# Most of a last projection moved from a stage of its own into the loop of transforms before it

### What is the reference?

```python
x1 = _c1x1(x, conv1_w)                      # x: group norm of layer 0's sum, 192 -> 48 channels
x_0, x_05, x_1 = (x1[:, :C0], x1[:, C0:C1 - C0], x1[:, C1 - C0:C1])     # 16 channels each
Fre = _frft2d(x_05.astype(C64), angle)      # fractional transform of rows and columns
mag, pha = (jnp.abs(Fre), jnp.angle(Fre))
mag_out = _c1x1(_c3x3(mag * mask1, mag_s_w, mag_s_b) * mask1 + _c1x1(mag * mask2, mag_f_w, mag_f_b) * mask2, mag_w, mag_b)
pha_out = _c1x1(pha, pha_w, pha_b)
Fre_out = jax.lax.complex(mag_out * jnp.cos(pha_out), mag_out * jnp.sin(pha_out))
ifrft = jnp.abs(_frft2d(Fre_out, -angle))
...                                         # x_1: rfft2, abs and angle, two 1x1, irfft2
return _c1x1(jnp.concatenate([x_0o, ifrft, x_1o], axis=1), conv2_w)     # 48 -> 192 channels
# and around it: x = x + _L1_conv_ref(_gn(x), ...)
```

### What does the change do?

The first 104 of 128 blocks of 1,024 pixels (images 0 to 5, and half of image 6) are projected and added inside `layer1_planes`. A block takes two pairs of products: output channels 0 to 127 for both halves of the block, and then channels 128 to 191 for both halves, one in each half of the array's columns; each half of the block sits in its own 64 rows of the array. Three additions of DVE follow. PE and DVE take a block at set points of the steps: ten in the mixing and the inverse part of a turn, six in the next forward part, two to three turns behind the forward transform of that image. Four buffers are filled and stored by GpSimd's DMA queue, five loads and three stores a block. To make room, the products of the mixing write to two PSUM banks and not four, and the polar form works in three planes and not four. `layer1_out` keeps the remaining 12 chunks of 2,048 pixels.

```diff
--- before.py
+++ after.py
-def layer1_out(nc, y, cat, w2T, out, nb):
+def layer1_out(nc, y, cat, w2T, out, chunks):
...
-                with sp.Fori(0, nb) as b:
-                    with sp.Fori(0, per // 2) as i:
-                        for q in range(2):
-                            sp.wait_ge(summed, b * (8 * per) + (i * 16 + 8 * q - 8) + SEED)
-                            sp.dma_start(cin[q][0:C1], catv[:, b, bass.ds((i * 2 + q) * px, px)]).then_inc(c_in[q], 16)
-                            sp.dma_start(yin[q][:], yv[:, b, :, bass.ds((i * 2 + q) * px, px)]).then_inc(y_in[q], 16)
+                for n, (b, k) in enumerate(chunks):
+                    q = n % 2
+                    sp.wait_ge(summed, 8 * n - 8 + SEED)
+                    sp.dma_start(cin[q][0:C1], catv[:, b, k * px:(k + 1) * px]).then_inc(c_in[q], 16)
+                    sp.dma_start(yin[q][:], yv[:, b, :, k * px:(k + 1) * px]).then_inc(y_in[q], 16)
...
-def layer1_planes(nc, x1, cat, consts, mixes, biases, mask, scratch, nb):
+def layer1_planes(nc, x1, cat, consts, mixes, biases, mask, scratch, y, w2T, out, nb):
...
+    C1 = cat.shape[1]
+    HI = P // 2
+    BLOCK = 8 * SIDE
+    PART = BLOCK // 2
+    BLOCKS = SIDE * SIDE // BLOCK
...
-        t = sb("t", [P, 4, ALL])
+        t = sb("t", [P, 3, ALL])
...
-        ps_c = [ctx.enter_context(nc.psum_tensor(f"ps_c{q}", [P, 512], F32)) for q in range(4)]
+        ps_c = [ctx.enter_context(nc.psum_tensor(f"ps_c{q}", [P, 512], F32)) for q in range(2)]
+        ps_o = [ctx.enter_context(nc.psum_tensor(f"ps_d{q}", [P, PART], F32)) for q in range(2)]
+        w2o = sb("w2o", [HI + C1, 2 * HALF])
+        oy = [sb(f"by{q}", [P, BLOCK + PART]) for q in range(4)]
+        oc = [sb(f"bc{q}", [HI + C1, PART]) for q in range(4)]
...
+        ON_MIXED = {0: 0, 2: 1}
+        ON_INVERSE = {1: 2, 5: 3, 9: 4, 13: 5, 17: 6, 21: 7, 25: 8, 29: 9}
+        ON_FORWARD = {3: 10, 8: 11, 13: 12, 18: 13, 23: 14, 28: 15}
+        ON_LAST = {n: k - 2 for n, k in ON_INVERSE.items()}
+        LATER = 2
         def turns(forward, mixed, inverse, angles, eng):
-            forward(0, 0, None)
-            angles(None, 0)
-            forward(1, 32, None)
-            mixed(0, 1)
-            inverse(None, 0, 1)
-            with eng.Fori(1, nb - 1) as i:
-                forward(i + 1, i * 64, i - 1)
-                mixed(i, i + 1)
-                inverse(i - 1, i * 64 + 32, i + 1)
-            angles(nb - 2, None)
-            mixed(nb - 1, None)
-            inverse(nb - 2, (nb - 1) * 64, None)
-            angles(nb - 1, None)
-            inverse(nb - 1, (nb - 1) * 64 + 32, None)
+            forward(0, 0, None, None)
+            angles(None, 0, None)
+            forward(1, 32, None, None)
+            mixed(0, 1, None)
+            inverse(None, 0, 1, None)
+            forward(2, 64, 0, None)
+            mixed(1, 2, None)
+            inverse(0, 96, 2, None)
+            forward(3, 128, 1, None)
+            mixed(2, 3, 0)
+            inverse(1, 160, 3, 0)
+            with eng.Fori(3, nb - 1) as i:
+                forward(i + 1, i * 64, i - 1, i - 3)
+                mixed(i, i + 1, i - 2)
+                inverse(i - 1, i * 64 + 32, i + 1, i - 2)
+            angles(nb - 2, None, nb - 4)
+            mixed(nb - 1, None, nb - 3)
+            inverse(nb - 2, (nb - 1) * 64, None, nb - 3)
+            angles(nb - 1, None, nb - 3)
+            inverse(nb - 1, (nb - 1) * 64 + 32, None, nb - 2, ON_LAST)
...
+        parts = ((slice(0, P), slice(0, P), slice(0, BLOCK), 0),
+                 (slice(P, P + HI), slice(0, HI), slice(BLOCK, BLOCK + PART), 0),
+                 (slice(P, P + HI), slice(HI, P), slice(BLOCK, BLOCK + PART), PART))
...
+            @block.gpsimd
+            def _(pool):
+                for at in (0, HI):
+                    pool.dma_start(w2o[at:at + C1], w2T[0:C1, :]).then_inc(o_const, 16)
+                def load_block(m, k, q):
+                    px = k * BLOCK
+                    for ch, at, cols, lo in parts:
+                        pool.dma_start(oy[q][at, cols], yv[ch, m, px + lo:px + lo + cols.stop - cols.start]).then_inc(o_y[q], 16)
+                    pool.dma_start(oc[q][0:C1, :], catv[:, m, px:px + PART]).then_inc(o_c[q], 16)
+                    pool.dma_start(oc[q][HI:HI + C1, :], catv[:, m, px + PART:px + BLOCK]).then_inc(o_c[q], 16)
+                def store_block(m, k, q):
+                    px = k * BLOCK
+                    pool.wait_ge(o_added, m * (3 * BLOCKS) + (3 * k + 3 + SEED))
+                    pool.sem_inc(o_turn, 1)
+                    for ch, at, cols, lo in parts:
+                        pool.dma_start(ov[ch, m, px + lo:px + lo + cols.stop - cols.start], oy[q][at, cols]).then_inc(o_stored[q], 16)
+                def image(m, some, ahead):
+                    for k in some:
+                        store_block(m, k, k % 4)
+                        if k + 3 - BLOCKS >= ahead:
+                            continue
+                        if not (isinstance(m, int) and m == 0 and k == 0):
+                            pool.wait_ge(o_stored[(k + 3) % 4], m * (12 * BLOCKS) + 48 * ((k + 3) // 4))
+                            pool.sem_inc(o_turn, 1)
+                        if k + 3 == BLOCKS:
+                            pool.wait_ge(cat_out, m * 16 + 48)
+                            pool.sem_inc(o_turn, 1)
+                        load_block(m + (k + 3) // BLOCKS, (k + 3) % BLOCKS, (k + 3) % 4)
+                pool.wait_ge(cat_out, 32)
+                pool.sem_inc(o_turn, 1)
+                for k in range(3):
+                    load_block(0, k, k)
+                image(0, range(BLOCKS), 3)
+                with pool.Fori(1, nb - 2) as m:
+                    image(m, range(BLOCKS), 3)
+                image(nb - 2, range(BLOCKS // 2), -BLOCKS // 2)
+                for q in range(4):
+                    pool.wait_ge(o_stored[q], (nb - 2) * (12 * BLOCKS) + 48 * 2)
             @block.tensor
             def _(pe):
-                for s in (pass1, pass2, mix_mm):
+                for s in (pass1, pass2, mix_mm, o_mm):
                     pe.sem_inc(s, SEED)
                 pe.wait_ge(const_in, 16 * 9)
-                def transform(base, first, second):
+                pe.wait_ge(o_const, 32)
+                def block_first(m, k):
+                    q = k % 4
+                    pe.wait_ge(o_c[q], m * (8 * BLOCKS) + (32 * (k // 4) + 32))
+                    pe.wait_ge(o_added, m * (3 * BLOCKS) + (3 * k + SEED))
+                    pe.sem_inc(o_pe, 1)
+                    for h in range(2):
+                        mm = nc.tensor.matmul(ps_o[h][:], w2o[HI * h:HI * h + C1, 0:P], oc[q][HI * h:HI * h + C1, :], start=True, stop=True)
+                    mm.then_inc(o_mm, 1)
+                def block_second(m, k):
+                    q = k % 4
+                    pe.wait_ge(o_added, m * (3 * BLOCKS) + (3 * k + 1 + SEED))
+                    pe.sem_inc(o_pe, 1)
+                    for h in range(2):
+                        mm = nc.tensor.matmul(ps_o[0][HI * h:HI * h + HI, :], w2o[HI * h:HI * h + C1, P:P + HI], oc[q][HI * h:HI * h + C1, :], start=True, stop=True, skip_group_check=True)
+                    mm.then_inc(o_mm, 1)
...
+                def between_steps(n, m, points):
+                    if m is not None:
+                        if n in points:
+                            block_first(m, points[n])
+                        if n - LATER in points:
+                            block_second(m, points[n - LATER])
...
-                        pe.wait_ge(mix_ev, i * GROUPS + (n - 3 + SEED))
+                        pe.wait_ge(mix_ev, i * GROUPS + (n - 1 + SEED))
...
-                            mm = nc.tensor.matmul(ps_c[n % 4][:, 0:cols], mix[:, w, :], src, start=(k == 0), stop=(k == len(products) - 1))
+                            mm = nc.tensor.matmul(ps_c[n % 2][:, 0:cols], mix[:, w, :], src, start=(k == 0), stop=(k == len(products) - 1))
...
+                        if m is not None:
+                            if j in ON_MIXED:
+                                block_first(m, ON_MIXED[j])
+                            if j - 1 in ON_MIXED:
+                                block_second(m, ON_MIXED[j - 1])
...
-                    nc.scalar.activation(t[:, 1, :], t[:, 3, :], ACT.Arctan).then_inc(pol_a, 1)
+                    nc.scalar.activation(t[:, 1, :], t[:, 1, :], ACT.Arctan).then_inc(pol_a, 1)
...
-                        mark(v.tensor_tensor(t3, t0, t1, ALU.min))
+                        mark(v.tensor_tensor(t1, t0, t1, ALU.min))
...
-                        mark(v.tensor_tensor(t0, t1, t0, ALU.is_gt))
+                        mark(v.tensor_tensor(t0, t2, t0, ALU.is_gt))
...
+                def add_first(m, k):
+                    q = k % 4
+                    dve.wait_ge(o_y[q], m * (12 * BLOCKS) + (48 * (k // 4) + 48))
+                    dve.wait_ge(o_mm, m * (2 * BLOCKS) + (2 * k + 1 + SEED))
```

(125 more changed lines are left out.)

8 lines of the change are left out of this document (4 added, 4 removed).

### Where does the old version spend its time?

One profiled execution on the slowest core, in us unless ns is written; L12 is line 12 of the kernel. 1 busy time (PEld: TensorE's weight loads), 2 busy tenths in 40 slices (PEclk: granted clock), 3 DMA queues, 4 the chain that ended last, 5 costly groups with the idle time before them and its releaser, 6 DMA issues. The chain is left out here.

```text
span 8331.0 us, 211248 instructions
## 1 busy us (share of the span) xinstructions
PE 6700.5 (80%) x86718; PEld 3521.8 (42%) x86718; DVE 2809.0 (34%) x4866; ACT 2277.2 (27%) x4814; POOL 1143.7 (14%) x2116
## 2 busy tenths in 40 slices
PE   0299898989988989889989899996664888775777
PEld 0144444444444444444444444452123566553222
DVE  7522222222222222222222222220006776753444
ACT  0133332333332333233323233331112444431000
POOL 0022221222222222222222122220000000000000
PEclk9999999989999999999999999997776999987888
DMA  8698988988989898889888899997972443543999
GB/s 341 212 221 209 222 197 217 219 201 216 222 205 215 215 211 218 212 206 219 214 217 205 214 222 213 231 228 204 249 194 59 104 116 90 115 101 108 348 345 338
DMA packets 1082414, 1727.17 MB, mean 207 GB/s; under 512 B 198045, under 2 KB 858318, under 8 KB 1033422
## 3 DMA queue, kind: packets, MB, share of 16 engines
q1 hardware_dynamic: 957646, 1313.15, 63.2%
q0 software_dynamic: 100352, 274.89, 12.3%
q10 hardware_dynamic: 23552, 125.85, 4.3%
HBM read 600.54 MB, written 293.86 MB: 107 GB/s over the span
## 5 line engine op out<-in xcount | busy, mean ns | idle before, releaser
L475 PE MATMUL ps_cv<-pa,mats 32*32 32x260 f32 x67584 | 1690.7, 400 | 456.1 <-issue 322.4
L407 POOL DMA_DIRECT2D gp<-gq x2112 | 1143.5, 561 | 4498.5 <-DVE gq L682 3843.7
L499 PE MATMUL ps_out<-gp,wout 128*128 128x256 f32 (+1 forms) x8448 | 1529.0, 387 | 69.2 <-issue 68.5
L682 DVE TENSOR_TENSOR gq<-ps_cv,gq 128x260 f32<-128x260 f32 (+1 forms) x2176 | 754.8, 410 | 2244.1 <-PE ps_cv L475 2236.5
L475 PEld LDWEIGHTS ps_cv<-pa,mats 32*32 32x32 f32 x67584 | 882.1, 105 | 1344.4 <-issue 1126.3
L499 PEld LDWEIGHTS ps_out<-gp,wout 128*128 128x128 f32 (+1 forms) x8448 | 1065.7, 164 | 522.7 <-issue 302.0
L450 PE MATMUL ps_in<-xs,wcur 128*128 128x512 f32 x2048 | 1129.3, 675 | 28.8 <-DVE bcur L724 24.5
L586 ACT ACTIVATE gq<-ps_cv 128x260 f32<-128x260 f32 (+1 forms) x2176 | 645.7, 383 | 1553.0 <-PE ps_cv L475 1541.2
L563 ACT ACTIVATE ha<-ps_in,bcur 128x512 f32<-128x512 f32 x1024 | 651.9, 689 | 1253.6 <-PE ps_in L453 1253.6
L696 DVE TENSOR_TENSOR xr<-ps_out,xr 128x512 f32<-128x512 f32 (+2 forms) x400 | 270.5, 676 | 1708.7 <-PE ps_out L499 1697.2
L959 PE MATMUL ps_o<-oc,w 96*96 96x512 f32 x1024 | 524.9, 673 | 148.5 <-DMA oc<-cat_scratch 112.4
(11 more groups left out here) (147 smaller groups left out, 3642.5 us busy)
## 6 DMA issues: line engine op xcount, KB each, us to landing
pa<-ha SPq DMA_DIRECT2D x2048, 130.0 KB
gp<-gq POOLq DMA_DIRECT2D x2048, 130.0 KB
pa<-ha SPq DMA_DIRECT2D x2048, 129.5 KB
st_x<-x SPq DMA_DIRECT2D x32, 3072.0 KB, 10.0
yin<-y_scratch SPq DMA_DIRECT2D x64, 1536.0 KB, 9.3
oy<-y_scratch SPq DMA_DIRECT2D x64, 1536.0 KB, 14.6
out<-oo ACTq DMA_DIRECT2D x64, 1536.0 KB, 13.8
xs<-x SPq DMA_DIRECT2D x128, 512.0 KB
```

What stands on the lines that cost most here:

```text
L407: pool.dma_start(gp[q][:, 2 * c + n, pos, 0:w], gq[pos:P:4, c, 4 * n:4 * n + 4, 0:w]).then_inc(g_in[c], 16)
L475: mm = nc.tensor.matmul(ps_cv[i][B * j:B * j + B, 0:w], mats[B * i:B * i + B, dr, 8 * k + u, :], pa[B * i:B * i + B, k, u, dr * W:dr * W + w],
L499: mm = nc.tensor.matmul(out[at, lo * n:(lo + 1) * n].rearrange("p (r qy w) -> p r qy w", qy=1 if tail else 2, w=PC), wout[:, a, P:P + Q] i ...
L682: ins = nc.vector.tensor_tensor(g, ps_cv[i][:, 0:w], g, ALU.mult)
```

### What were the times without the change?

| | value |
|---|---|
| median of three runs | 8336.22 us (8323.74 to 8355.0) |
| the profiled execution: its own time, its span | 8332.79 us, 8331.0 us |
| first product of the transforms (L1208) begins | 6205.6 us |
| last stage: first chain piece in it, first product (L959) | 7658.05 us, 7668.7 us |
| busy over the span: PE, DVE, ACT, POOL | 80%, 34%, 27%, 14% |

### What did the forecast say?

The last stage was taken as bound by its transfers, DMA engines busy throughout at 347 GB/s. The terms -525 + 195 + 60 + 20 + 40 = -210 us gave 8,125 us, 8 times in 10 between 8,010 and 8,260 us.

### Did it help?

Change in run time: -2.3%.

The changed kernel takes 8147.75 us (median of four, 8112.85 to 8164.82) against 8329.98 us before: ratio 0.9772, 95% interval 0.9748 to 0.9796, so 2.3% faster and close to the forecast 8,125 us. The profiled execution took 8112.85 us.

A forecast was written before the change was run, and what follows sets the result against it.

The forecast's parts named there:

- A chunk's price: Last stage: each chunk takes 622 / 61, about 10.1 us, and nothing overlaps it.
- chunks off the last stage: Last stage: 12 of 64 chunks stay, so about 52 x 10.1 = 525 us leave the path.
- PE's products of 104 blocks, partly free in the tail: Transforms: 104 blocks at 2.35 us cost PE 244 us, less about 50 us in the tail, leaving 195 us.
- DVE's additions that don't overlap: Transforms: 104 x 3 additions of 0.68 us, 212 us, overlap PE partly; 60 us added for the rest.
- two banks in the mixing: Mixing: two PSUM banks in place of four add 20 us.
- regrouping waited for: Transforms: the regrouping through HBM, in small packets and in sequence, is at times waited for: 40 us.
- paid nearly in full in the full turns: Full turns: PE's added product time lengthens them almost fully, as its idle time is mostly short waits.
- The 30 us of short waits in a turn: Full turns: 30 us of PE's idle time per 191 us are mostly short waits.
- The tail: End of the transforms: PE idles for half of it and takes some 30 last blocks almost free, about 50 us.
- The DMA share: Transforms: about 28 MB an image of extra traffic lifts it to some 0.8 in turns of 150 to 185 us.
- The way to the other side: Transforms: regrouping queues behind block traffic, 60 us in each of six turns; additions and products don't overlap: 8,630 us; slower 0.08.

### Why was the prediction right, and where its terms were off?

The forecast was 8,125 us (8,010 to 8,260): 525 us leave the last stage, 315 come back in the transforms. Measured were 8147.75 us, and in the profiles 533 us less and 347 us more. (A chunk's price was worked out as 622 / 61, "about 10.1 us"; it is 10.2, and 52 of them are 530 us.) The main cause of the gain is shown by the two traces: 52 of 64 chunks left a stage in which the DMA engines were the limit (share 1.01 before, 0.99 after) and nothing overlapped them, and their transfers now run where the share had been 0.34 to 0.52; that stage fell from 662.3 to 129.4 us. With the moved blocks left out the kernel took 7841.44 us against 8316.61 before on the same chip. The moved work gives back 284 us of the stage over that floor, and room and code made for it 63 more. The sum was good in part by luck: the products were set 71 us too high, and the transfers, the banks, the additions and what was not foreseen 104 us too low.

| step of the forecast | forecast, us | stage in the runs, us |
|---|---|---|
| chunks off the last stage | -525 | -533 |
| PE's products of 104 blocks, partly free in the tail | +195 | +124, alone |
| DVE's additions that don't overlap | +60 | +63, on top of the products |
| two banks in the mixing | +20 | +33 |
| (not foreseen) longer forward parts behind the loop's jump, and the rest | 0 | +30 |
| transfers: regrouping waited for, and (not foreseen) late block loads | +40 | +98, on top of the arithmetic |

These are differences of one profiled execution each. By the ratios to the kernel before, the products are 146 us, the additions 59, the banks 28 and the transfers 82, so each row is good to some 20 us.

- **Products: the price of a pair was about right, the slack was put in the wrong place.** Each block was priced at two pairs of 1.17 us, to be "paid nearly in full in the full turns", and that step failed. PE was busy for 228 us more with the products alone and the stage 124 us longer. The blocks up to the last full turn (66 of them, 155 us at 2.35) cost 70 us, the 38 from the last inverse part of the loop on (89 us) cost 54. The 30 us of short waits in a turn, read as lost, took more than half of the work there, 85 of 155 us: while PE runs a block, ACT's copy and DVE's evacuation go on, and the next step waits less. The tail, expected to give back 50 us, gave 35 with the products alone; with additions and transfers too, its 38 blocks cost 122 us, 3.2 us each. Its idle time is that of angles and regroupings waited for; the angles are DVE's, and six blocks of additions an image stand between them.
- **Additions: right**, 63 us for the forecast's 60 and 212 us of DVE's work (204.8 measured). They show as PE's wait before a block's second pair, 65.7 us in the changed kernel.
- **Banks: right in direction, too small**: 33 us. With four banks back and no blocks, a mixing fell from 56.6 to 50.4 us (means of the full turns), and the kernel from 0.9427 to 0.9393 of the time before the change (7841.44 and 7814.03 us, on two chips).
- **Transfers: right mechanism, sized at less than half.** The DMA share was forecast at 0.8 and came out at 0.79; but a share over a turn doesn't tell which transfer is late. With the block transfers alone, the store of the inverse's result to cat landed in 28.8 us and not 12.9; the planes for the mixing are loaded into the same buffer behind it, and PE stood still for 32 us. Moving the same transfers out of the forward part took 84 us off the stage and the store back to 13.9 us. In the changed kernel the collision came in two places, where the store took 30.2 and 33.2 us and PE waited 26.4 and 37.1 us; in three turns of the loop it took 13.9 to 19.1 us and the mixing did not wait for it. Over the stage, PE waited for the planes before the mixing 85.8 us, against 10.1 with products and additions but no block transfers, and 23.0 us for late block loads, which the forecast had left out. So the transfers cost 143 us alone and 98 on top of products and additions. The Trainium skill, "DMA: Bandwidth & Descriptors", section Queues, rings and completion order, says that each of the 16 engines takes its queues' packets in rotation. The runs agree as far as they go, for SP's store took twice as long when GpSimd's queue was full beside it; rotation itself no run shows.
- **The way to the other side**, 8,630 us by 60 us of regrouping a turn and by additions and products that don't overlap, did not come: the transfers cost 12 us a turn on top of the arithmetic, and 23 alone (turns of 209.8, 198.3, 190.9 and 168.2 us: all, arithmetic alone, transfers alone, no blocks).

### What carries over to other kernels?

Moving work out of a transfer-bound stage into one with a DMA share of 0.39 was worth all that it had taken there (533 us), less what the host stage paid (347 us). To price that, leave out each part in the host stage: here 124 for products, 63 for additions, 98 for transfers and 63 for making room, of which a busy-time sum would have told only the first, and told it too high. Here short waits between engines in lockstep took inserted work well. The long waits for DMA in the tail took some of it without block transfers and less with them: 38 blocks cost 54 us with the products alone, 73 with additions, and 122 with transfers too. Before placing background transfers, find the store that must land before a load into the same buffer can be issued, and keep their traffic away from it.

### What did the runs show of the hardware that was not expected?

- A loop's jump back can cost 6 to 8 us. Before the change, forward parts behind the jump took 50.7 to 51.8 us; in the kernel without blocks 58.8 to 59.0, though the first pass of the loop took 52.3, and ACT stood for 6.06, 5.94 and 6.12 us waiting for no engine and no transfer of the kernel. Each of these three waits had three instruction packets beside it, while in the loop before the change no instruction packet moved between 6600 and 7440 us; so the wait goes with instructions loaded at the jump. Between 6205 and 7650 us the packets were 14 and 9 on the two instruction queues before, and 22 and 29 without blocks. In the changed kernel, with 25 and 34 between 6600 and 7440 us, such a start showed 4.53 and 6.70 us of PE's idle time put down to "issue". The Trainium skill, "Runtime: NRT & Kernel Launch", section Instruction fetch mechanics, says that instructions are fetched in blocks of 16 KiB; the first queue's 22 packets of 0.36 MB together, 16.4 KB each, agree. The second queue's 29 packets of 0.24 MB, 8.3 KB each, do not, and those at the jumps are of this kind. Why the loop had to load its instructions again in each pass, and the one before did not, stays open.
- A wait of 3 us can be paid twice, but is not always: behind 3.00 us without work a pair of products took 2.08 us and not 1.13, at a granted clock of 0.50, while behind 3.05 us in an earlier forward part of the same trace the granted clock was 1.00 for the next 4 us.
- The parts don't add up where they share idle time: transfers alone 143 us and arithmetic alone 187 us of the stage make 330, together they cost 284.
